# Pairwise bilinear interactions on eight cores: twelve raw weight slots, loads thirteen pairs ahead, seven result slots

## The chip, the cores and the metric

The kernel runs on the 8 cores of one Trainium2 chip. The time is the device time of the slowest core, in microseconds. The median of three runs of the kernel before is 341.03 us (340.77 to 342.69).

## The reference

There are 16 fields of 256 numbers for each of 4096 rows of the batch, and a weight matrix of 256 x 256 and a bias of 256 for each of the 120 pairs of fields (i < j). For every pair the kernel computes

```python
row_idx, col_idx = np.triu_indices(NUM_FIELDS, k=1)
p = emb_inputs[:, row_idx]
q = emb_inputs[:, col_idx]
out = jnp.einsum('bpe,pef->bpf', p, weight) * q + bias
```

All of it is float32.

## The kernel before

**Tiling.** Each core takes 512 rows of the batch. All 16 fields of these rows stay in the on-chip memory (`x_raw`, transposed: 128 partitions, 2 halves of the 256 numbers, 512 rows). The 120 pairs are computed one after the other in the order of the list `WALK`. In this text they are called pair 0 to pair 119 by their place in it. Pairs up to 83 go column by column, so that a new field is needed every few pairs: fields 5 to 15 are first used by pairs 10, 15, 21, 28, 35, 42, 49, 56, 63, 70 and 77. Pairs 84 to 119 need no new field, but new splits of fields that are there.

**Precision by splitting.** A float32 weight and a float32 field are each split into a high part (a cast, `w_hi`, `x_hi`) and the rest (`w_lo`, `x_lo`). A pair is 12 matmuls of 512 columns on TensorE (PE): two output halves, two input halves, and the three products low x high, high x low, high x high. They are summed in one of four PSUM slots of `xw`.

**Who does what.** VectorE (DVE) multiplies the sum of pair n with field j into a slot of `result` (L265), then does the splits that are listed beside that pair: the cast of a field (L239), the cast `w_hi` of the weights that are needed four pairs later (L223, for two pairs at a time, beside even pairs), and `x_lo` (L247), in this order. Field splits in the stretch of new fields stand beside pairs 5, 10, 16 and 23, and again from pair 80 on. GpSimd (POOL) makes `w_lo` from `w_raw` and `w_hi` (L302). ScalarE (ACT) adds the bias in place (L400). SyncE (SP) issues nearly all DMAs, in one queue: loads of weights (L171, two pairs or 512 KB each), loads of fields (L174, 512 KB) and one store of 512 KB for each pair (L186).

**What sets the order on SP.** Each load has a due number: a weight load for pairs n and n+1 has n - 1, a field one more than its first use. All loads that are due below `LOAD_LEAD` are issued before the first store. After that, ahead of the wait for the bias of pair n (L201), the loads with due number n + `LOAD_LEAD` are issued. A load of weights waits first until the slot that it overwrites has been split (`wait_w_split`). So loads and stores of different pairs lie behind each other in one queue.

**Slots.** `RAW_SLOTS` = 8 slots of raw weights, `WEIGHT_SLOTS` = 6 of split ones, `RESULT_SLOTS` = 9 results. With 9 result slots the multiplication of pair n waits until the store of pair n - 9 has landed (line 264). With four PSUM slots TensorE waits for the multiplication of pair n - 4. The last six pairs are handled in halves, and the last half in three chunks.

Of the kernel before, what the change touches and what calls it, by code (L numbers as in the profile page):

```python
# [32 lines left out]
FIRST_USE = [min(n for n, pair in enumerate(WALK) if field in pair) for field in range(FIELDS)]  # L33

DUO = 2
RAW_SLOTS = 8
WEIGHT_SLOTS = 6
SPLIT_SLOTS = 8
RESULT_SLOTS = 9
assert N % DUO == RAW_SLOTS % DUO == WEIGHT_SLOTS % DUO == 0  # L40

HEAD = RAW_SLOTS
W_PIECES = [(0, 1, slice(k, k + 1)) for k in range(HALVES)] + [(n, n + 1, ALL) for n in range(1, HEAD)]
HEAD_PIECES = len(W_PIECES)
W_PIECES += [(n, n + DUO, ALL) for n in range(HEAD, N, DUO)]
W_PIECES_DONE = [max(m for m, (a, b, _) in enumerate(W_PIECES) if a <= n < b) + 1 for n in range(N)]
DUO_SEMS = RAW_SLOTS // DUO

# [9 lines left out]
                 for row in range(LATE_ROWS, FIELDS - 1)]  # L60
HEAD_PAIRS = range(PSUM_SLOTS - 1, HEAD)
VECTOR_PIECES = sum(first < SPLIT_LEAD for first, _, _ in W_PIECES)
# [4 lines left out]
SECOND_LOADS = [(True, 3), (False, 6), (False, 7)]  # L67
W_LOADS = [(first - 1, False, m) for m, (first, _, _) in enumerate(W_PIECES) if first >= HEAD]
X_LOADS = [(min(FIRST_USE[j] + 1, FIRST_AS_ROW[j] - 1 if j < FIELDS - 1 else N), True, j)
           for j in range(HEAD_ROWS, FIELDS)]  # L70
LOADS = sorted(W_LOADS + X_LOADS)
LOAD_LEAD = 9

# [6 lines left out]
ALL_UNITS = UNITS + CHUNKS  # L82
CHUNK_SLOTS = [u % RESULT_SLOTS for u in range(len(UNITS), len(ALL_UNITS))]

# [10 lines left out]
def x_splits(n):  # L95

    return [row for row in range(1, FIELDS - 1)
            if (SPLIT_BESIDE[row] < 0 if n is None else SPLIT_BESIDE[row] == n)]


def w_at(piece, slots):
    first, end, k = piece
    return slice(first % slots, first % slots + end - first), k


def stores_into(slot, units):
    return sum(u % RESULT_SLOTS == slot for u in range(units))


def bilinear_interactions(nc, x_first, x, w_first, w_head, weight, bias, out):  # L110
    with ExitStack() as ctx:
        def sb(name, shape, dt):
            return ctx.enter_context(nc.sbuf_tensor(name, shape, dt))

        def sem(name):
            return ctx.enter_context(nc.semaphore(name))

        w_raw = sb("w_raw", [P, RAW_SLOTS, HALVES, EMBED], F32)
        w_hi = sb("w_hi", [P, WEIGHT_SLOTS, HALVES, EMBED], F32R)
# [3 lines left out]
        x_lo = sb("x_lo", [P, SPLIT_SLOTS, HALVES, ROWS], F32R)  # L123
        result = sb("result", [P, RESULT_SLOTS, HALVES, ROWS], F32)
        bias_sb = sb("bias_sb", [P, N, HALVES], F32)
# [21 lines left out]
        last_chunk_biased = sem("last_chunk_biased")  # L147
        stored = [sem(f"stored{s}") for s in range(RESULT_SLOTS)]

# [4 lines left out]
        def wait_w_split(engine, n):  # L154

            if W_PIECES_DONE[n] <= VECTOR_PIECES:
                engine.wait_ge(vector_w_split, W_PIECES_DONE[n])
            else:
                engine.wait_ge(w_split, W_PIECES_DONE[n] - VECTOR_PIECES)

        @block.sync
        def _(sp):
            def load_pair(n):
                sp.dma_start(w_raw[:, n], w_head[n - 1]).then_inc(head_w_loaded[n + HALVES - 1], 16)

            def load_duo(m):
                first, end, k = W_PIECES[m]
                duo = m - HEAD_PIECES
                wait_w_split(sp, end - 1 - RAW_SLOTS)
                slots, _ = w_at(W_PIECES[m], RAW_SLOTS)  # L170
                sp.dma_start(w_raw[:, slots], weight[duo]).then_inc(duo_loaded[duo % DUO_SEMS], 16)  # L171

            def load_field(field):
                sp.dma_start(x_raw[:, field], x[field - 1]).then_inc(x_loaded[field - 1], 16)  # L174

            def load(loads):
                for _, is_field, index in loads:
                    if is_field:
                        load_field(index)
                    else:  # L180
                        load_duo(index)

            def store(u):
                n, halves, rows = ALL_UNITS[u]
                slot = u % RESULT_SLOTS
                sp.dma_start(out[OUT_INDEX[n], :, halves, rows], result[:, slot, halves, rows]  # L186
                             ).then_inc(stored[slot], 16)

            for k in range(HALVES):
                sp.dma_start(x_raw[:, 0, k], x_first[k]).then_inc(first_field_loaded[k], 16)  # L190
            for is_field, index in FIRST_LOADS:
                load_field(index) if is_field else load_pair(index)
            sp.dma_start(bias_sb[:], bias).then_inc(bias_loaded, 16)
            for is_field, index in SECOND_LOADS:
                load_field(index) if is_field else load_pair(index)
            load(due for due in LOADS if due[0] < LOAD_LEAD)

            for u, (n, halves, _) in enumerate(UNITS):
                if halves.start == 0:
                    load(due for due in LOADS if due[0] == n + LOAD_LEAD)  # L200
                sp.wait_ge(biased, u + 1)  # L201
                store(u)


            for c in range(len(CHUNKS) - 1):
                sp.wait_ge(chunk_biased, c + 1)
                store(len(UNITS) + c)

            late = [slot for slot in range(RESULT_SLOTS) if slot not in CHUNK_SLOTS] + CHUNK_SLOTS
            for slot in late:  # L210
                sp.wait_ge(stored[slot], 16 * stores_into(slot, len(ALL_UNITS)))

        @block.vector
        def _(dve):
            def make_w_hi(m):
                if m < HEAD_PIECES:
                    dve.wait_ge(head_w_loaded[m], 16)  # L217
                else:
                    duo = m - HEAD_PIECES
                    dve.wait_ge(duo_loaded[duo % DUO_SEMS], 16 * (duo // DUO_SEMS + 1))  # L220
                raw, k = w_at(W_PIECES[m], RAW_SLOTS)
                split, _ = w_at(W_PIECES[m], WEIGHT_SLOTS)
                nc.vector.tensor_copy(w_hi[:, split, k], w_raw[:, raw, k]).then_inc(w_hi_made, 1)  # L223
# [13 lines left out]
            def make_x_hi(row):  # L237
                dve.wait_ge(x_loaded[row - 1], 16)
                nc.vector.tensor_copy(x_hi[:, row % SPLIT_SLOTS], x_raw[:, row]).then_inc(x_hi_made, 1)  # L239
# [18 lines left out]
            for u, (n, halves, rows) in enumerate(UNITS):  # L258
# [11 lines left out]
                for row in x_splits(n):  # L270
                    if row >= HEAD_ROWS:
                        make_x_hi(row)
                if n < HEAD:
                    for row in x_splits(n):
                        make_x_lo(row)
                for m in w_splits(n):
                    make_w_hi(m)
                if n >= HEAD:
                    for row in x_splits(n):
# [176 lines left out]
```

## Time and profile before

| | us |
|---|---|
| median of three runs | 341.03 |
| the profiled execution | 340.33 |
| its span, slowest core (cores 1 and 7) | 338.8 |
| PE busy | 332.1 |
| DVE busy | 212.1 |
| ACT busy | 167.3 |
| POOL busy | 148.5 |

The span runs from the first to the last instruction of a core. The execution is 1.5 us longer than the span of its slowest core. The spans of the eight cores lie between 337.7 and 338.8 us. The granted clock is 1.00 on nearly all of them (0.997 and 0.999 on two). The 103.19 MB that one core moves are 305 GB/s on average over the span.

### The profile page before, as it was taken

To read this page: it belongs to the slowest core of one execution; us is meant where nothing else is said; L and a number is where in the kernel's file an instruction comes from. 1 tells how busy PE (TensorE), PEld (TensorE's weight loads), DVE (VectorE), ACT (ScalarE), POOL (GpSimd) and SP (SyncE) were. 2 spreads that over 40 slices of the span, in tenths; PEclk is the share of its full clock that TensorE was granted. 3 is DMA by queue.
4 is the path that set the end of the run, shared out by engine and by line. 5 is a ranking of instruction groups with operands and counts; after the bars stand their busy time and mean duration, and the time that the engine had idled before them with its cause. 6 is when DMAs were issued, how large, how long until landed. Compare 5 with 4: busy or idle time off the path is not lost.

```text
span 338.8 us, 4704 instructions; the slowest of 8 cores (337.7 to 338.8 us)
## 1 busy us (share of the span) xinstructions
PE 332.1 (98%) x1471; PEld 273.8 (81%) x1471; DVE 212.1 (63%) x226; ACT 167.3 (49%) x251; POOL 148.5 (44%) x64
## 2 busy tenths in 40 slices
PE   7999999999999999999999999999999999999995
PEld 4788888888888888888888888888888888888884
DVE  2978766566555555556565555558776776668643
ACT  3276454544444555544444555444445554544554
POOL 0145445444453525344453535345444645365510
PEclk9999999999999999999999999999999999999998
DMA  7999999999999999999999999999999989989565
GB/s 169 307 320 341 304 357 312 354 290 369 296 355 298 358 313 341 341 310 342 307 335 325 338 325 337 341 277 297 275 284 284 301 301 287 285 275 310 206 248 173
DMA packets 30408, 103.19 MB, mean 305 GB/s; under 512 B 3376, under 2 KB 4144, under 8 KB 30384
## 3 DMA queue, kind: packets, MB, share of 16 engines
q1 hardware_dynamic: 29952, 102.57, 94.7%
q10 hardware_dynamic: 432, 0.33, 0.5%
q8 instruction: 12, 0.20, 0.3%
q14 instruction: 12, 0.10, 0.1%
HBM read 39.97 MB, written 62.91 MB: 304 GB/s over the span
## 4 chain that ended last, share of the span: by engine, by line
PE 96%; DMA 2%; DVE 1%; issue 0%; ACTq 0%; DVEq 0%
PE xw L316 96%; DMA w_raw<-w_first 2%; DVE w_lo L229 0%; DVE w_hi L223 0%; ACTq L383 0%; DVE x_lo L234 0%; DVE result L288 0%; DVE result L293 0%; DVEq L226 0%; DVEq L292 0%; DVEq L291 0%; DVEq L287 0%; DVEq L286 0%; DVEq L217 0%
## 5 line engine op out<-in xcount | busy, mean ns | idle before, releaser
L400 ACT ACTIVATE result<-result,bias_sb 128x512 f32<-128x512 f32 x239 | 160.8, 719 | 158.7 <-DVE result L265 155.7
L302 POOL TENSOR_TENSOR w_lo<-w_raw,w_hi 128x1024 fp32r<-128x1024 f32 (+1 forms) x60 | 148.3, 2472 | 174.2 <-DVE w_hi L223 174.2
L265 DVE TENSOR_TENSOR result<-xw,x_raw 128x1024 f32<-128x1024 f32 (+1 forms) x125 | 147.1, 1177 | 114.9 <-PE xw L316 113.4
L316 PE MATMUL xw<-x_hi,w_hi 128*128 128x512 f32 (+1 forms) x484 | 184.9, 388 | 1.3 <-ACT x_hi L390 1.3
L316 PE MATMUL xw<-x_hi,w_lo 128*128 128x512 f32 (+1 forms) x484 | 184.9, 388 | 0.4 <-DVE w_lo L229 0.4
L316 PE MATMUL xw<-x_lo,w_hi 128*128 128x512 f32 (+1 forms) x484 | 184.9, 388 | 0.0
L316 PEld LDWEIGHTS xw<-x_hi,w_hi 128*128 128x128 f32 x484 | 90.7, 188 | 20.4 <-issue 2.1
L316 PEld LDWEIGHTS xw<-x_hi,w_lo 128*128 128x128 f32 x484 | 90.9, 188 | 19.5 <-issue 0.8
L316 PEld LDWEIGHTS xw<-x_lo,w_hi 128*128 128x128 f32 x484 | 90.8, 188 | 18.8
L223 DVE CAST w_hi<-w_raw 128x1024 fp32r<-128x1024 f32 (+2 forms) x65 | 42.4, 652 | 6.1 <-DMA w_raw<-w_first 6.1
L247 DVE TENSOR_TENSOR x_lo<-x_raw,x_hi 128x1024 fp32r<-128x1024 f32 x14 | 17.8, 1270 | 1.4 <-ACT x_hi L378 1.3
L239 DVE CAST x_hi<-x_raw 128x1024 fp32r<-128x1024 f32 x11 | 7.9, 718 | 0.0
L378 ACT ACTIVATE x_hi<-x_raw 128x512 fp32r<-128x512 f32 x6 | 3.4, 620 | 4.0 <-DMA x_raw<-x 4.0
L322 PE MATMUL xw<-const-bfloat16-1.0 128*128 128x256 bf16 x19 | 4.2, 418 | 1.1 <-PEq L420 1.1
L322 PEld LDWEIGHTS xw<-const-bfloat16-1.0 128*128 128x128 bf16 x19 | 2.7, 146 | 2.1 <-issue 1.1
L229 DVE TENSOR_TENSOR w_lo<-w_raw,w_hi 128x512 fp32r<-128x512 f32 (+1 forms) x5 | 2.9, 586 | 0.5
L390 ACT ACTIVATE x_hi<-x_raw 128x512 fp32r<-128x512 f32 x2 | 1.3, 632 | 3.2 <-DMA x_raw<-x_first 3.2
L386 ACT ACT_TABLE_LOAD x1 | 1.3, 1283 | 2.0 <-PEq L420 2.0
L288 DVE TENSOR_TENSOR result<-xw,x_raw 128x128 f32<-128x128 f32 (+1 forms) x3 | 1.0, 337 | 0.6 <-PE xw L316 0.6
L234 DVE TENSOR_TENSOR x_lo<-x_raw,x_hi 128x512 fp32r<-128x512 f32 x2 | 1.4, 684 | 0.0
L408 ACT ACTIVATE result<-result,bias_sb 128x256 f32<-128x256 f32 (+1 forms) x2 | 0.8, 440 | 0.0
L293 DVE TENSOR_SCALAR result<-result,bias_sb 128x128 f32<-128x128 f32 x1 | 0.3, 287 | 0.2 <-DVE result L288 0.2
(5 smaller groups left out, 0.6 us busy)
## 6 DMA issues: line engine op xcount, KB each, us to landing
out<-result SPq DMA_DIRECT2D x114, 512.0 KB, 11.6
w_raw<-weight SPq DMA_DIRECT2D x56, 512.0 KB, 12.4
x_raw<-x SPq DMA_DIRECT2D x15, 512.0 KB, 12.9
out<-result SPq DMA_DIRECT2D x11, 256.0 KB, 2.7
w_raw<-w_head SPq DMA_DIRECT2D x7, 256.0 KB, 9.0
x_raw<-x_first SPq DMA_DIRECT2D x2, 256.0 KB, 4.8
w_raw<-w_first ACTq DMA_DIRECT2D x2, 128.0 KB, 4.9
out<-result SPq DMA_DIRECT2D x1, 128.0 KB, 2.9
```

The source lines that it names most:

```text
L223: nc.vector.tensor_copy(w_hi[:, split, k], w_raw[:, raw, k]).then_inc(w_hi_made, 1)
L229: nc.vector.tensor_tensor(w_lo[:, split, k], w_raw[:, raw, k], w_hi[:, split, k].bitcast(F32), ALU.subtract).then_inc(vector_w_split, 1)
L234: nc.vector.tensor_tensor(x_lo[:, 0, k], x_raw[:, 0, k], x_hi[:, 0, k].bitcast(F32), ALU.subtract).then_inc(first_x_split, 1)
L239: nc.vector.tensor_copy(x_hi[:, row % SPLIT_SLOTS], x_raw[:, row]).then_inc(x_hi_made, 1)
L247: nc.vector.tensor_tensor(x_lo[:, slot], x_raw[:, row], x_hi[:, slot].bitcast(F32), ALU.subtract).then_inc(x_split, 1)
L265: nc.vector.tensor_tensor(result[:, u % RESULT_SLOTS, halves, rows], xw[:, u % PSUM_SLOTS, halves, rows], x_raw[:, j, halves, rows], ALU.m ...
L302: nc.gpsimd.tensor_tensor(w_lo[:, split, k], w_raw[:, raw, k], w_hi[:, split, k].bitcast(F32), ALU.subtract).then_inc(w_split, 1)
L316: done = nc.tensor.matmul(xw[:, u % PSUM_SLOTS, half, rows], w[:, n % WEIGHT_SLOTS, k, f], xs[:, row, k, rows], start=start and t == 0, st ...
L322: nc.tensor.matmul(xw[:, PSUM_SLOTS - 1, 0, 0:WARM_COLUMNS], ones[:, 0:P], ones, start=True, stop=True)
L378: made = nc.scalar.activation(x_hi[:, row % SPLIT_SLOTS, k], x_raw[:, row, k], ACT_IDENTITY)
L386: nc.scalar.activation(table[:], nc.const_aps.tensor(0.0, [P, 1], F32), ACT_IDENTITY)
L400: added = nc.scalar.activation(result[:, u % RESULT_SLOTS, half, rows], result[:, u % RESULT_SLOTS, half, rows], ACT_IDENTITY, bias=bias_s ...
```

## The change

Four weight slots more and two result slots less, which takes the same memory (a weight slot is 2 KB of a partition, a result slot 4 KB). The loads are issued four pairs earlier, and those of fields too. The first eight pairs are still loaded one by one. Loads into slots that nobody has used yet wait for nothing. The semaphores for weight loads are six in place of four.

```diff
-RAW_SLOTS = 8
+RAW_SLOTS = 12
 WEIGHT_SLOTS = 6
 SPLIT_SLOTS = 8
-RESULT_SLOTS = 9
+RESULT_SLOTS = 7
...
-HEAD = RAW_SLOTS
+HEAD = 8
...
-LOAD_LEAD = 9
+LOAD_LEAD = 13
...
             def load_duo(m):
                 first, end, k = W_PIECES[m]
                 duo = m - HEAD_PIECES
-                wait_w_split(sp, end - 1 - RAW_SLOTS)
+                if end > RAW_SLOTS:
+                    wait_w_split(sp, end - 1 - RAW_SLOTS)
                 slots, _ = w_at(W_PIECES[m], RAW_SLOTS)
```

On SP, from the load of field 4 to the store of pair 5 (`out<-result` is a store, `w_raw<-weight` the weights of two pairs, `x_raw<-x` a field), before:

```order
L174 DMA x_raw<-x 128x1024
L171 DMA w_raw<-weight 128x1024 [waits vector_w_split] x2
L186 DMA out<-result 128x1024 [waits biased] x2
L171 DMA w_raw<-weight 128x1024 [waits w_split]
L174 DMA x_raw<-x 128x1024
L186 DMA out<-result 128x1024 [waits biased] x2
L171 DMA w_raw<-weight 128x1024 [waits w_split]
L186 DMA out<-result 128x1024 [waits biased] x2
```

and in the changed kernel, from the same load to the store of pair 5:

```order
L175 DMA x_raw<-x 128x1024
L172 DMA w_raw<-weight 128x1024 x2
L172 DMA w_raw<-weight 128x1024 [waits vector_w_split]
L175 DMA x_raw<-x 128x1024
L172 DMA w_raw<-weight 128x1024 [waits vector_w_split]
L187 DMA out<-result 128x1024 [waits biased] x2
L172 DMA w_raw<-weight 128x1024 [waits w_split]
L187 DMA out<-result 128x1024 [waits biased]
L175 DMA x_raw<-x 128x1024
L187 DMA out<-result 128x1024 [waits biased]
L172 DMA w_raw<-weight 128x1024 [waits w_split]
L187 DMA out<-result 128x1024 [waits biased] x2
```

Ahead of the first store there are now five of these transfers in place of two, and ahead of the fourth store (pair 3) ten in place of seven. Later it is the same: ahead of the store of pair n stand the loads that are due up to n + 13 in place of n + 9. That is two weight loads more, and a field too where one is due among those four numbers (for pairs 3, 9 and 51 it is, with the due numbers 16, 22 and 64).

On DVE, around the multiplication of pair 10 (the third row before and now, which waits for `x_loaded5`), before:

```order
L223 CAST w_hi<-w_raw 128x1024 [waits duo_loaded2]
L265 TENSOR_TENSOR result<-xw,x_raw 128x1024 [waits summed,stored0]
L265 TENSOR_TENSOR result<-xw,x_raw 128x1024 [waits summed,x_loaded5,stored1]
L239 CAST x_hi<-x_raw 128x1024 [waits x_loaded4]
L223 CAST w_hi<-w_raw 128x1024 [waits duo_loaded3]
L247 TENSOR_TENSOR x_lo<-x_raw,x_hi 128x1024 [waits x_hi_made]
```

and in the changed kernel:

```order
L224 CAST w_hi<-w_raw 128x1024 [waits duo_loaded2]
L266 TENSOR_TENSOR result<-xw,x_raw 128x1024 [waits summed,stored2]
L266 TENSOR_TENSOR result<-xw,x_raw 128x1024 [waits summed,x_loaded5,stored3]
L240 CAST x_hi<-x_raw 128x1024 [waits x_loaded4]
L224 CAST w_hi<-w_raw 128x1024 [waits duo_loaded3]
L248 TENSOR_TENSOR x_lo<-x_raw,x_hi 128x1024 [waits x_hi_made]
```

The work behind it is in the same order. What moved is the store that is waited for: that of pair 3 (slot 3) in place of that of pair 1.

## Rows read from the trace of the kernel before

**Rows 1.** The page: its first line, and busy time by engine.
```profile
span 338.8 us, 4704 instructions; the slowest of 8 cores (337.7 to 338.8 us)
...
PE 332.1 (98%) x1471; PEld 273.8 (81%) x1471; DVE 212.1 (63%) x226; ACT 167.3 (49%) x251; POOL 148.5 (44%) x64
```
**Rows 2.** The page: shares of the chain that ended last.
```profile
PE 96%; DMA 2%; DVE 1%; issue 0%; ACTq 0%; DVEq 0%
```
**Rows 3.** Stretches, core 7: length, busy by engine, clock, DMA share, GB/s.
```profile
40.00:70.00 30.00, 30.00 (x134) 24.86 (x133) 19.95 (x21) 14.80 (x23) 16.09 (x6) 1.00 1.04 332
...
250.00:280.00 30.00, 30.00 (x134) 24.86 (x133) 22.01 (x23) 14.80 (x23) 14.91 (x6) 1.00 0.96 298
```
**Rows 4.** DMAs issued from 45 to 60 us, core 7: KB, median us to landing.
```profile
out<-result SPq DMA_DIRECT2D x6, 512.0 KB, 13.9
w_raw<-weight SPq DMA_DIRECT2D x3, 512.0 KB, 14.0
```
**Rows 5.** The same from 220 to 250 us.
```profile
out<-result SPq DMA_DIRECT2D x11, 512.0 KB, 6.0
```
**Rows 6.** Chain of waits, core 7, in time: start us, us, what.
```profile
12.51 0.70 DVE w_lo L229
13.21 0.14 issue
13.35 321.90 PE xw L316 x1428
```
**Rows 7.** Timeline, core 7, multiplication of pair 10 to pair 14: start us, us, what.
```profile
38.36 1.23 DVE L265 TENSOR_TENSOR result<-xw,x_raw 128x1024 f32<-128x1024 f32 x1 [1.56 <-PE xw L316]
...
40.93 3.25 POOL L302 TENSOR_TENSOR w_lo<-w_raw,w_hi 128x1024 fp32r<-128x1024 f32 x1 [3.78 <-DVE w_hi L223]
...
46.11 0.39 PE L316 MATMUL xw<-x_hi,w_lo 128*128 128x512 f32 x1
```
**Rows 8.** Store of pair 5, core 7: when it is issued, us to landing.
```profile
L186 SPq DMA_DIRECT2D out<-result x1: 332/332/332, 28.9 to 28.9; - x1
...
DMA to landing us min/median/max: 12.4/12.4/12.4
```
**Rows 9.** Timeline, core 5, multiplication of pair 16 to pair 20.
```profile
54.28 1.23 DVE L265 TENSOR_TENSOR result<-xw,x_raw 128x1024 f32<-128x1024 f32 x1 [1.43 <-PE xw L316]
...
56.86 3.25 POOL L302 TENSOR_TENSOR w_lo<-w_raw,w_hi 128x1024 fp32r<-128x1024 f32 x1 [3.64 <-DVE w_hi L223]
...
62.11 0.39 PE L316 MATMUL xw<-x_hi,w_lo 128*128 128x512 f32 x1
```
**Rows 10.** Store of pair 11, core 5: when it is issued, us to landing.
```profile
L186 SPq DMA_DIRECT2D out<-result x1: 333/333/333, 44.5 to 44.5; - x1
...
DMA to landing us min/median/max: 13.9/13.9/13.9
```
**Rows 11.** Timeline, core 7, multiplication of pair 58 to pair 62.
```profile
168.85 1.23 DVE L265 TENSOR_TENSOR result<-xw,x_raw 128x1024 f32<-128x1024 f32 x1 [1.50 <-PE xw L316]
...
170.82 2.40 POOL L302 TENSOR_TENSOR w_lo<-w_raw,w_hi 128x1024 fp32r<-128x1024 f32 x1 [2.97 <-DVE w_hi L223]
...
176.67 0.39 PE L316 MATMUL xw<-x_hi,w_lo 128*128 128x512 f32 x1
```
**Rows 12.** Store of pair 53, core 7: when it is issued, us to landing.
```profile
L186 SPq DMA_DIRECT2D out<-result x1: 332/332/332, 158.0 to 158.0; - x1
...
DMA to landing us min/median/max: 13.3/13.3/13.3
```
**Rows 13.** Spans and granted clock of two cores.
```profile
core 5: 338.4 us, clock 1.000
...
core 7: 338.8 us, clock 1.000
```
**Rows 14.** Stretches again, core 7, columns as in Rows 3.
```profile
100.00:130.00 30.00, 30.00 (x134) 24.82 (x134) 16.48 (x16) 14.80 (x24) 14.40 (x6) 1.00 1.04 316
...
190.00:220.00 30.00, 30.00 (x134) 24.82 (x134) 17.07 (x17) 14.81 (x23) 12.23 (x6) 1.00 1.03 336
```

## The prediction

> **What bounds the kernel now.** I read the page first. TensorE is busy for 332.1 of 338.8 us [rows 1], and the chain of work that ended last is TensorE for 96% [rows 2]. Then the stretches: TensorE is busy for the whole of each, 30.00 of 30.00 us [rows 3]. From 13.35 us on the chain is one unbroken row of matmuls, 321.9 us long [rows 6]. Before it lies the first loading and splitting, and behind it some 3.5 us of last results. So there is no stall for an earlier load to take away. TensorE has never waited for a weight since 13.35 us. The loads ahead of that point keep their places in the queue, so the start stays as it is. The change can only cost or do nothing, unless it shortens the matmuls, and the clock is at 1.00 already [rows 3].
>
> The second resource is the DMA queue. From 40 to 70 us its engines are busy all the time (share 1.04) at 332 GB/s, and the rates are 316 and 336 GB/s in the other stretches with new fields [rows 3, 14]. A store takes 13.9 us to land there and a load 14.0 us [rows 4]. When the last field is in, the share falls below 1 (0.96 at 298 GB/s) and a store takes 6.0 us [rows 3, 5]. The reader should see in this that most of the 14 us is standing in line: loads and stores take equally long, and both get quick when less is asked for. The change puts more into this line.
>
> **What the change does, part by part.**
>
> Loads four pairs earlier. Every store of the full stretch now has two more weight loads ahead of it, and a field too where one is due: 1.0 or 1.6 MB. At 332 GB/s [rows 3] that is 3.2 or 4.7 us of later landing. This holds as long as the line never runs empty, which it doesn't up to about 220 us. I take the bytes to leave the line in the order of issue and at the old rate. A store with three transfers more ahead of it then lands when the third transfer behind it landed before. That needs no rate: it is read off the trace. For pair 3 the third transfer behind it is the store of pair 5, for pair 9 that of pair 11, for pair 51 that of pair 53 (a weight load and two stores each).
>
> Seven result slots. The multiplication of pair n now waits for the store of pair n - 7. This wait is what can cost. Queued behind it on VectorE are the field cast, the cast `w_hi` of the weights of four pairs later, and `x_lo`. Behind `w_hi` GpSimd waits to make `w_lo`, and behind that TensorE waits to start the pair.
>
> - Pair 10, core 7. The store of pair 3 lands with the old place of pair 5: 28.9 + 12.4 = 41.3 us [rows 8]. The multiplication began at 38.36 [rows 7], so it is 2.9 us late. What it can afford: GpSimd ended the weights of pair 14 at 40.93 + 3.25 = 44.18, and TensorE took them at 46.11 [rows 7], 1.93 us later. About 0.14 of this is needed to pass the word on [rows 6], which leaves 1.8. TensorE stalls for 2.9 - 1.8 = 1.1 us.
> - Pair 16, core 5. The store of pair 9 lands at 44.5 + 13.9 = 58.4 [rows 10]. The multiplication began at 54.28 [rows 9], so it is 4.1 us late. The weights of pair 20 were ready at 56.86 + 3.25 = 60.11 and taken at 62.11 [rows 9]: 2.00, less 0.14, is 1.86. TensorE stalls for 2.3 us, counted from the old times.
> - Pair 58, core 7. The store of pair 51 lands at 158.0 + 13.3 = 171.3 [rows 12], against 168.85 [rows 11]: 2.5 us late. But beside this pair no field is split, so GpSimd takes 2.40 us and not 3.25 and begins earlier. It ended at 173.22, and TensorE came at 176.67 [rows 11]: 3.45, less 0.14, is 3.3. No stall, with 0.8 us to spare.
>
> Stalls at different places don't add up. A stall moves all later dates of TensorE back, while the line of transfers, always full, goes on by its own clock. So the later stores are less late by as much. What a core loses is its largest excess: 1.1 us on core 7 and 2.3 us on core 5. The other cores run by the same order with lines of similar length, and I take them to lie between or near these two.
>
> More raw slots, six semaphores, loads without a wait. The load into a slot waits for the split of the same pair as before (the slot count and the lead both grew by four), so SP waits no longer than now. The loads without a wait come before anything that depends on them. I cost all this at nothing; the cover is that SP has long waits for the bias anyway. The four-slot PSUM ring would allow a multiplication to be about 7 us late (three pairs of 2.72 us, less its own 1.23), so it does not bind. In the last stretch stores land soon after issue [rows 5], and seven slots are 19 us of matmuls. Nothing is lost there, and nothing gained, since TensorE sets the end.
>
> **The sum.** Core 5: 338.4 [rows 13] + 2.3 = 340.7. Core 7: 338.8 [rows 13] + 1.1 = 339.9. The slowest goes from 338.8 to 340.7, or +1.9. Against the profiled execution that is 340.33 + 1.9 = 342.2; against the median of the runs, 341.03 + 1.9 = 342.9. The two differ by the run to run spread only; I forecast 342.5, and take 341.5 to 343.8 as the range of this case. I chose core 5's term over core 7's because the slowest core counts.
>
> Two rules of the Trainium skill bear on this, and the sum above does not use them. "DMA: Bandwidth & Descriptors", rules for kernel authors, says to issue a DMA early and wait for it late, as its fixed cost is then overlapped. By that rule the larger lead is free and the time stays at 340.3. The row of 13.9 us to landing speaks against it here, as what is early for a load is late for the store behind it. The same page gives about 358 GB/s per core as the limit of the memory (its specifications). At that rate the three transfers would be an estimated 4.4 us and not 4.7, the stall some 0.3 us smaller, and the time 342.2.
>
> **Rivals.**
>
> *The line doesn't push back (no loss).* If stores pass loads in the DMA engines, since one reads the memory and the other writes it, stores would land as now. Seven slots are 7 x 2.72 = 19.0 us, and a store has landed about 13.9 + 2.7 us after its multiplication began (13.9 is the median of [rows 4]; the 2.7 is the multiplication and the bias). That leaves over 2 us. Against it: both kinds take equally long [rows 4]. It gives 340.3 to 341.0. Chance 0.2.
>
> *A deeper line is also a slower one (clearly slower).* The line would hold about 4 us more of transfers. If this cost rate, each later store would be later still, and the places from pair 30 to 60 would decide, where now 0.8 us is to spare on core 7. Over the 120 us from 40 to 160 us a loss of 1.7% is 2.0 us, which uses up the 0.8 and exceeds the 1.1 that is lost anyway. From there it decides. With 3.3%, which is within what the stretches differ by now (316 to 336 GB/s [rows 14]), it is 4 us, and the loss is 2.5 + 4.0 - 3.3 = 3.2 us on core 7. With 1 us more, as between core 7 and core 5 at the early places, the slowest core loses 4.2: 344.5 us. For it speaks that the line is at its limit; against it that loads come in the same mix. Chance 0.22.
>
> *Faster.* Only if the matmuls run shorter with another pattern of transfers, or if the early loads smooth the line; no row shows a matmul that waits for either. 340.3 less at most 2: chance 0.03.
>
> **How the numbers follow.** The forecast case, 341.5 to 343.8, has 0.55; no loss 0.2; slower line 0.22; faster 0.03. The range 340.6 to 345.0 holds the forecast case, some two thirds of the second, and over half of the third: about 0.8. A measurement of this kernel can tell 0.5%, or 1.7 us, from no change, so the border is 342.7. Faster by more has 0.03. Within it are the no loss case (0.2) and a good half of the forecast case (0.3): 0.5. Slower by more has the rest of the forecast case (0.25) and the slower line (0.22): 0.47.
>
> **What would show it.** Right: VectorE's multiplications wait for stores in some tens of places between pairs 7 and 66, up to 3 or 4 us each, and none after. The median of a store from 45 to 60 us to landing is 17 to 19 us, not 13.9. TensorE has its only new idle time at pairs 14 and 20, released by `w_lo` of GpSimd, 1 to 3 us in all. Wrong: stores that land after 14 us as before (no push-back); a rate of the full stretch that is below 325 GB/s, with TensorE idle around pairs 34 to 62 (a slower line); or idle time at the start, before 13 us.

## The result

The changed kernel is slower by 1.04%: the ratio of its runs to those of the kernel before is 1.0104 (95% interval 1.0076 to 1.0132), which is 344.6 us against 341.08. The median of its four runs is 345.22; one of them was disturbed on two cores and is not in the ratio. The range of the prediction (340.6 to 345.0) holds the time by the ratio, near its upper end; the forecast of 342.5 was 2 us too low, and the time lies above the forecast case (341.5 to 343.8). On two later occasions, on two chips, the same kernel was 0.48% (0.28 to 0.67) and 0.25% (0.13 to 0.37) slower. So the direction is certain and the size belongs partly to the occasion.

The profiled execution took 344.07 us, with a span of 342.5 us. The page of the changed kernel, which is to be held against [rows 1, 2]:

```profile
span 342.5 us, 4702 instructions; the slowest of 8 cores (339.8 to 342.5 us)
...
PE 333.8 (97%) x1471; PEld 274.2 (80%) x1471; DVE 211.7 (62%) x226; ACT 166.6 (49%) x251; POOL 148.3 (43%) x64
...
PE 84%; DMA 8%; POOL 2%; ACT 1%; issue 1%; SPq 1%; DVE 1%; DVEq 0%; ACTq 0%; POOLq 0%
```

The chain that ended last was TensorE for 96% and is now 84%. A DMA stands in it with 8%, and in the list by line 5% are stores (`out<-result`). The chain no longer goes along TensorE alone: it crosses to VectorE's wait for a store and back.

Where the wait is shows in the list of waits of the slowest core, core 4 (who waits, for what: us in total, times, longest):

```profile
DVE result L266 <- DMA out<-result: 76.0, 59, 3.0
DVE result L266 <- PE xw L317: 41.7, 43, 2.8
...
PE xw L317 <- POOL w_lo L303: 2.6, 2, 2.0
```

The kernel before has no wait of VectorE for a store at all. Now there are 59. But only 2.6 us in two places (ahead of pairs 14 and 70) reach TensorE through GpSimd. On core 0 it is 2.9 us in three places, ahead of pairs 12, 14 and 20:

```profile
PE xw L317 <- POOL w_lo L303: 2.9, 3, 1.5
```

The store of pair 3 took 12.1 us to land on core 4 in the kernel before and takes 17.1 us now, 5.0 us more (first before, then the changed kernel):

```profile
DMA to landing us min/median/max: 12.1/12.1/12.1
```

```profile
DMA to landing us min/median/max: 17.1/17.1/17.1
```

The transfers issued from 45 to 60 us took this long on core 4 (KB, median us to landing). The stores had taken 15.1 us on that core before; the 13.9 us in [rows 4] are those of core 7, which now has 15.9:

```profile
out<-result SPq DMA_DIRECT2D x5, 512.0 KB, 17.5
w_raw<-weight SPq DMA_DIRECT2D x3, 512.0 KB, 16.8
```

The place is the one of [rows 7], on another core. The multiplication of pair 10 on core 4 before, and then the timeline of core 4 in the changed kernel from that multiplication to the start of pair 14:

```profile
37.77 1.22 DVE L265 TENSOR_TENSOR result<-xw,x_raw 128x1024 f32<-128x1024 f32 x1 [1.56 <-PE xw L316]
```

```profile
41.52 1.23 DVE L266 TENSOR_TENSOR result<-xw,x_raw 128x1024 f32<-128x1024 f32 x1 [2.27 <-DMA out<-result]
...
42.66 0.68 DVE L240 CAST x_hi<-x_raw 128x1024 fp32r<-128x1024 f32 x1
...
43.26 0.68 DVE L224 CAST w_hi<-w_raw 128x1024 fp32r<-128x1024 f32 x1
...
43.86 1.22 DVE L248 TENSOR_TENSOR x_lo<-x_raw,x_hi 128x1024 fp32r<-128x1024 f32 x1
...
44.09 3.21 POOL L303 TENSOR_TENSOR w_lo<-w_raw,w_hi 128x1024 fp32r<-128x1024 f32 x1 [4.61 <-DVE w_hi L224]
...
47.44 0.47 PE L317 MATMUL xw<-x_hi,w_lo 128*128 128x512 f32 x1 [1.96 <-POOL w_lo L303]
```

VectorE sat idle for 2.27 us until the store had landed, and the multiplication began 3.75 us later than before. The cast of the weights and GpSimd, which ended at 47.30, came as much later, and TensorE was idle for 1.96 us. In the kernel before GpSimd was done 1.93 us ahead of TensorE in [rows 7], so about half of the delay was covered.

There is a second loss behind it that no step of the prediction has. The rows of TensorE on core 4 after that pause, and the granted clock (the third number from the end in the stretches):

```profile
48.23 0.63 PE L317 MATMUL xw<-x_hi,w_lo 128*128 128x512 f32 x1
48.66 0.63 PE L317 MATMUL xw<-x_lo,w_hi 128*128 128x512 f32 x1
...
51.22 0.57 PE L317 MATMUL xw<-x_lo,w_hi 128*128 128x512 f32 x1
51.62 0.39 PE L317 MATMUL xw<-x_hi,w_hi 128*128 128x512 f32 x1
```

```profile
47.00:48.00 1.00, 0.56 (x3) 0.50 (x4) 1.00 (x2) 1.00 (x3) 0.30 (x1) 1.00 0.98 221
48.00:52.00 4.00, 4.00 (x12) 3.15 (x11) 1.50 (x2) 1.91 (x4) 2.37 (x1) 0.57 1.04 327
52.00:60.00 8.00, 8.00 (x37) 6.61 (x36) 3.89 (x4) 3.29 (x6) 2.40 (x1) 1.00 1.04 338
```

From 48.2 to 51.6 us the matmuls start 0.43 us apart in place of 0.23: TensorE runs at the lower of its two levels, 1.2 GHz. It had been idle for 1.96 us just before. From 47.44 to 51.62 us eleven matmuls took 4.2 us in place of 2.5, which is 1.7 us lost. So the stall cost core 4 nearly twice its length. This happened on core 4 alone: on core 5 TensorE was idle for 1.78 us at the same place, and the granted clock behind it stayed at 1.00. Nor does the clock explain the other runs of this comparison: in the one of 345.61 us the slowest core took 344.1 us with a mean granted clock of 1.000.

### The profile page after: what moved, and what is told of

Its sections match the earlier page's. It is cut to its first block, busy times and chain, and to the rows that moved or that the text cites. A ratio compares the mean times of both kernels' runs of the same rounds, so it can differ in the third digit from the quotient of the medians.

```text
span 342.5 us, 4702 instructions; the slowest of 8 cores (339.8 to 342.5 us)
## 1 busy us (share of the span) xinstructions
PE 333.8 (97%) x1471; PEld 274.2 (80%) x1471; DVE 211.7 (62%) x226; ACT 166.6 (49%) x251; POOL 148.3 (43%) x64
## 4 chain that ended last, share of the span: by engine, by line
PE 84%; DMA 8%; POOL 2%; ACT 1%; issue 1%; SPq 1%; DVE 1%; DVEq 0%; ACTq 0%; POOLq 0%
PE xw L317 84%; DMA out<-result 5%; DMA bias_sb<-bias 3%; POOL w_lo L303 2%; ACT result L401 1%; SPq L164 1%; DVE w_hi L224 0%; DVE result L266 0%; ACT x_hi L379 0%; SPq L175 0%; SPq L191 0%; DVE x_hi L240 0%; DVE result L289 0%; DVE result L294 0%; DVE x_lo L248 0%
```

## The experiments

All times are against the kernel before, run on the same chip beside them. The theory was that two halves are needed: loads further ahead lengthen the line that a store stands in, and seven result slots make VectorE wait for it; this costs only where weights and a field are split beside the same pair (10 and 16). The rivals were that seven slots are too few by themselves, that the longer line costs by itself, and that every wait for a store costs.

**One half at a time: the slots.** There was no memory for twelve raw slots and nine result slots, so room was made by leaving out a part of the computation: TensorE reads `x_hi` where it read `x_lo`, so the product high x low is missing from the sums, and `x_lo` needs two slots. VectorE still makes it. First a control, with seven slots:

```diff
-        x_lo = sb("x_lo", [P, SPLIT_SLOTS, HALVES, ROWS], F32R)
+        x_lo = sb("x_lo", [P, 2, HALVES, ROWS], F32R)
...
-                nc.vector.tensor_tensor(x_lo[:, slot], x_raw[:, row], x_hi[:, slot].bitcast(F32),
+                nc.vector.tensor_tensor(x_lo[:, row % 2], x_raw[:, row], x_hi[:, slot].bitcast(F32),
...
-                            done = products(u, half, k, [(w_lo, x_hi), (w_hi, x_lo), (w_hi, x_hi)],
+                            done = products(u, half, k, [(w_lo, x_hi), (w_hi, x_hi), (w_hi, x_hi)],
```

> A control for the next run. The changed kernel with one part of the computation altered: the third product reads x_hi in place of x_lo, so x_lo needs two slots in place of eight and 24 KB of a partition come free. VectorE still makes x_lo, at the same place and in the same time, and all waits stay. Both theories: as the changed kernel, some 3 to 4 us over the kernel before (344 to 345.5 us), with TensorE idle ahead of pairs 14 and 20 on GpSimd's w_lo and VectorE waiting for stores for 70 to 90 us in all. If it is within 1 us of the kernel before, the altered read matters and the next run tells nothing.

Measured: ratio 1.0045 (1.0027 to 1.0063), a loss of 1.4 us. That is less than the expected 344 us or more, which went by the first comparison, but clearly a loss, and the same as that of the unaltered kernel on that chip later (1.0048). So leaving the product out does not change the loss. Then with nine slots:

```diff
-RESULT_SLOTS = 7
+RESULT_SLOTS = 9
```

> The control with nine result slots in place of seven: the lead of 13 and the twelve raw slots stay. Theory A (the wait for a store seven pairs back): no multiplication waits for a store, TensorE has no new idle time, and the time is that of the kernel before, 340.5 to 341.5 us. Theory B (a longer line of transfers costs by itself, by its lower rate or by memory traffic beside the matmuls): the time stays at 343 us or more. Either way the rate of the line from 45 to 160 us tells if the depth of the line lowers it: about 320 GB/s if it does, 328 if the waits did.

Measured: ratio 0.999 (0.997 to 1.0009). The loss is gone, and there is no wait for a store in the list of waits. The line stayed long. Stores from 45 to 60 us (16.5 to 19.3 us on the eight cores), and the stretch from 45 to 160 us (its last number is the rate):

```profile
out<-result SPq DMA_DIRECT2D x5, 512.0 KB, 17.7
```

```profile
45.00:160.00 115.00, 115.00 (x509) 95.24 (x508) 68.11 (x68) 57.12 (x86) 51.65 (x22) 1.00 1.04 325
```

TensorE is busy for 115.00 of 115.00 us with stores that take 17.7 us. A long line costs nothing if nobody waits for it. That rules out the rival of the longer line by itself. The rate lies between the two that were expected (320 and 328), so depth lowers it a little: at this lead without waits by about 1%.

**The other half: the lead.**

```diff
-LOAD_LEAD = 13
+LOAD_LEAD = 9
```

> The changed kernel with its lead set back from 13 to 9: seven result slots, twelve raw slots, six semaphores. Theory A: a store lands after some 14 us again, which is inside of what seven slots allow by 1.1 to 1.7 us on most cores and beyond it by under 1 us at a few places; TensorE is not held up, 340.5 to 341.5 us. A rival (seven slots are too few by themselves, whatever the lead): 343 us or more, with TensorE idle ahead of pair 14. The rate of the line should be 326 to 330 GB/s if depth is what lowers it.

Measured: ratio 1.0001 (0.9991 to 1.0011). Seven slots alone cost nothing either. The stores landed after 13.9 us on the slowest core (median, 45 to 60 us), where the kernel before has 13.9 to 15.4 on its cores. In the list of waits of that core no multiplication waits for a store. Both halves are needed.

**How much lead.** With a lead of 11:

```diff
-LOAD_LEAD = 13
+LOAD_LEAD = 11
```

> The changed kernel with a lead of 11 in place of 13. Ahead of a store stands one weight load more than in the kernel before, and a field where one is due among the next two numbers; for pair 3 no field is (16 is beyond 14), for pair 9 none (22 is beyond 20). So stores of pairs 3 and 9 land 1.6 us later than before and not 4.7. Theory A: the multiplications of pairs 10 and 16 are up to 1.5 us late, less than the 1.8 us that the weights behind them can afford on nearly all cores: no loss or up to 0.4 us. If the loss goes with the lead in proportion, half of the changed kernel's.

Measured: ratio 1.0001 (0.9986 to 1.0015), TensorE busy for 115.00 of 115.00 us. VectorE waits for stores all the same:

```profile
DVE result L266 <- DMA out<-result: 42.7, 36, 2.1
```

36 waits and 42.7 us, and not a microsecond of them reaches the end. The loss doesn't go with the lead in proportion; it begins when what the weights can afford is used up.

**Fields alone back to the old lead,** weights thirteen ahead:

```diff
-X_LOADS = [(min(FIRST_USE[j] + 1, FIRST_AS_ROW[j] - 1 if j < FIELDS - 1 else N), True, j)
+FIELD_DELAY = 4
+X_LOADS = [(min(FIRST_USE[j] + 1, FIRST_AS_ROW[j] - 1 if j < FIELDS - 1 else N) + FIELD_DELAY * (j > HEAD_ROWS), True, j)
```

> The changed kernel with fields 5 to 15 loaded with the old lead of 9, weights with 13. Ahead of the stores of pairs 3 and 9 stand two transfers more than before in place of three, so they land some 1.6 us earlier than in the changed kernel. Theory A: the multiplications of pairs 10 and 16 are late by 1.5 to 2.5 us in place of 3.5 to 4.5, and TensorE is held up for 0 to 1 us: 341 to 342.3 us, with what is left ahead of pairs 14 or 20. If the time stays at 344 or more, the early fields are not what tips the balance.

Measured: ratio 1.0016 (1.0006 to 1.0027), 0.5 us, or 340.9 us, just under the expected 341 to 342.3. Loading the fields later takes away about two thirds of the loss that the changed kernel has on this chip (1.0048). The run moves all eleven fields; that those ahead of the stores of pairs 3 and 9 count most is argued from the places of the stalls. What is left is 1.0 us in one place (`PE xw <- POOL w_lo`) on the slowest core.

**Fewer slots at the old lead.**

```diff
-RESULT_SLOTS = 7
+RESULT_SLOTS = 6
...
-LOAD_LEAD = 13
+LOAD_LEAD = 9
```

> Lead of 9 as before and only six result slots. One slot less than seven is 2.72 us less for a store; by the trace of the kernel before the multiplications of pairs 10 and 16 would then be 1.0 and 1.2 us late on core 7 and 1.7 and 2.1 us on core 5, against some 1.8 us that can be afforded. Theory A: VectorE waits for stores in dozens of places, but the time is only 0 to 0.6 us over the kernel before. A rival (every wait of VectorE for a store costs, as it delays all that stands behind): 2 us or more over.

Measured: ratio 0.9998 (0.998 to 1.0017), with a median 0.4 us above. On the slowest core VectorE waits 25 times for stores, 44.4 us, and TensorE 0.5 us in one place:

```profile
DVE result L266 <- DMA out<-result: 44.4, 25, 3.4
PE xw L317 <- POOL w_lo L303: 0.5, 1, 0.5
```

So the working from the old trace (late by 1.0 to 2.1 us at pairs 10 and 16, some 1.8 affordable) gave about the right size for another combination of lead and slots too (TensorE was idle for 0.2 to 0.5 us on four of the cores), and a wait for a store doesn't cost as such.

**The changed kernel again.**

> The changed kernel itself, unaltered, beside the runs that follow. In its first trace the line of transfers moved 319 to 322 GB/s from 45 to 160 us on every core where the kernel before moved 329, and the loss was 3.5 us; in the control with the altered read (seven slots, lead 13) it moved 325 to 327 and the loss was 1.5 us. Theory A1 (the lower rate belongs to that occasion, not to the kernel): here the rate is 325 or more and the time 1.2 to 2.5 us over the kernel before. Theory A2 (reading x_lo in place of x_hi, as the true kernel does, slows the line): 319 to 322 GB/s again and 3 to 4 us over.

Measured: ratio 1.0048 (1.0028 to 1.0067), a median 1.5 us above. On the slowest core:

```profile
DVE result L266 <- DMA out<-result: 72.0, 57, 2.9
...
PE xw L317 <- POOL w_lo L303: 1.6, 2, 0.9
```

Two stalls of TensorE, ahead of pair 14 (0.71 us idle) and pair 20. The line moved 323 GB/s from 45 to 160 us on that core, against 320 in the first trace, and reading `x_lo` does not slow it: the other cores had up to 327.

**A third time.**

> The changed kernel once more, unaltered, for its spread from occasion to occasion: it was 1.04% over the kernel before in the first comparison, where its line moved 319 to 322 GB/s from 45 to 160 us, and 0.48% over in the second, with 323 to 328. If the rate of the line sets the loss, the two go together again: with 325 or more 1.2 to 2.2 us over, in between in between, with 320 or less 3 us or more. If the loss is large with a quick line, or small with a slow one, the rate is not what tells the two occasions apart.

Measured: ratio 1.0025 (1.0013 to 1.0037), 0.9 us. The stretch from 45 to 160 us on the slowest core, first in the first trace and then in this one:

```profile
45.00:160.00 115.00, 113.04 (x493) 93.11 (x492) 67.39 (x68) 55.73 (x84) 51.54 (x22) 0.99 1.04 320
```

```profile
45.00:160.00 115.00, 113.99 (x502) 93.81 (x501) 67.42 (x68) 56.24 (x85) 52.60 (x22) 1.00 1.04 324
```

The three occasions order as expected: 320, 323 and 324 GB/s go with 1.04, 0.48 and 0.25%. Between the last two the rate hardly differs, so it is not all; there the loss at pair 20 was nearly absent (one core of eight had 0.3 us). The expected 1.2 to 2.2 us was missed on the low side.

**Casting the weights first,** beside the pairs with a field to split:

```diff
-                for row in x_splits(n):
-                    if row >= HEAD_ROWS:
-                        make_x_hi(row)
...
                 for m in w_splits(n):
                     make_w_hi(m)
+                if n >= HEAD:
+                    for row in x_splits(n):
+                        if row >= HEAD_ROWS:
+                            make_x_hi(row)
```

> The changed kernel with one change of order on VectorE: beside pairs 10, 16 and 23, and from 80 on, the cast of the weights goes ahead of the cast of the field. That gives the weights of pairs 14 and 20 about 0.6 us, and 0.85 us more if GpSimd is no longer slowed by the split beside it (3.25 us before, 2.40 elsewhere). Theory A: the stalls ahead of pairs 14 and 20 shrink by 0.6 to 1.4 us each; on most cores nothing is left, and the time is 0 to 0.8 us over the kernel before. If the multiplications' lateness acts through something else than GpSimd's w_lo (PSUM slots, x_lo), it stays as the changed kernel, 1.2 us or more over.

Measured: ratio 1.0028 (1.0016 to 1.004), 1.0 us by the ratio against 1.6 of the changed kernel on the same chip; the intervals overlap, and the expected 0 to 0.8 us was just missed. The stall changed its cause. On core 2, from the multiplication of pair 10 on:

```profile
40.37 1.23 DVE L266 TENSOR_TENSOR result<-xw,x_raw 128x1024 f32<-128x1024 f32 x1 [1.89 <-DMA out<-result]
...
42.34 2.71 POOL L306 TENSOR_TENSOR w_lo<-w_raw,w_hi 128x1024 fp32r<-128x1024 f32 x1 [4.23 <-DVE w_hi L224]
42.91 3.23 DVE L248 TENSOR_TENSOR x_lo<-x_raw,x_hi 128x1024 fp32r<-128x1024 f32 x1
```

GpSimd needs 2.71 us and not 3.25, and the weights are ready in time. But now it is VectorE that is slowed beside it: `x_lo` takes 3.23 us where it took 1.22, and TensorE waits for `x_lo` (0.8 us on this core). Whichever of the two started first kept the other back.

**Splitting the fields beside odd pairs.**

```diff
-SPLIT_BESIDE = [first - SPLIT_LEAD for first in FIRST_AS_ROW[:LATE_ROWS]]
+SPLIT_BESIDE = [first - SPLIT_LEAD - (first in (14, 20)) for first in FIRST_AS_ROW[:LATE_ROWS]]
```

> The changed kernel with the splits of fields 4 and 5 one pair earlier, beside pairs 9 and 15 (odd pairs, which have no weights to cast) in place of 10 and 16. In the trace of the changed kernel TensorE lost 0.3 to 1.2 us ahead of pair 14 and up to 1.1 ahead of pair 20, on GpSimd's w_lo; with the casts in the other order it lost nearly as much on VectorE's x_lo, which then took 3.23 us beside GpSimd in place of 1.22. Theory A (the late store costs only where weight and field splits come together): GpSimd takes 2.4 us for the weights of pairs 14 and 20 and ends 1.4 us earlier, x_lo is done ahead of it, and the loss of 1.6 us falls to 0 to 0.5 us, though the waits for stores stay as many. If the lateness of the stores costs as such, the loss stays above 1.2 us.

Measured: ratio 1.0026 (0.9998 to 1.0053): unclear, and no better than the unaltered changed kernel had on this chip at another time (1.0025). So no gain in time is shown. The trace says more than the time. Seven of the eight cores have no stall of TensorE on `w_lo` or `x_lo`, with spans of 337.8 to 339.0 us, which is the kernel before. Core 7 for one:

```profile
DVE result L266 <- DMA out<-result: 44.3, 38, 2.3
```

Core 0 alone took 340.6 us, with 1.3 us of idle TensorE in three places (ahead of pairs 28, 30 and 50), and the slowest core makes the time:

```profile
DVE result L266 <- DMA out<-result: 77.2, 64, 3.0
...
PE xw L317 <- POOL w_lo L303: 1.3, 3, 0.7
```

So pairs 10 and 16 were indeed the places on most cores. On core 0 the theory that only they cost does not hold: GpSimd made the weights of pairs 28, 30 and 50 in 2.40 us, with no field split beside them, and they were late all the same. The change has nothing to win even with pairs 10 and 16 mended, and one core that is held up elsewhere is enough to lose.

**A line that is slower by force.** Into both kernels went 24 loads more of 96 KB, 3% of the traffic of that stretch:

```diff
+                if duo % 2 and duo < 2 * EXTRA:
+                    e = duo // 2
...
+                    sp.dma_start(x_raw[:, 0, e % 4 // 2, e % 2 * 256:e % 2 * 256 + 192],
+                                 x[0, :, 0, 0:192]).then_inc(extra_loaded[e % 4], 16)
                 sp.dma_start(w_raw[:, slots], weight[duo]).then_inc(duo_loaded[duo % DUO_SEMS], 16)
```

> The changed kernel with 24 loads more of 96 KB, one ahead of every second load of weights up to pair 103, into the place of field 0 that nobody reads any more: 3% more for the line to carry, to imitate the line that was 2 to 3% slower in the first trace of the changed kernel. If the larger loss there (4 us) came from the slower line: 343 us or more, 1.5 us or more above the changed kernel on the same chip, with new stalls of TensorE also between pairs 43 and 75. If not: as the changed kernel, 341.3 to 342.3.

> The same 24 loads in the kernel before (lead 9, nine result slots). All theories: a store lands later by up to 3 to 6 us at the end of the full stretch, which nine slots (24.5 us) allow; no wait for stores that costs, 340 to 340.8 us. If it is slower by over 1 us, the added traffic costs by itself and the run beside it tells nothing.

Measured: the changed kernel with them 1.0286 (1.0223 to 1.0348), 9.7 us, and the kernel before with them 1.0166 (1.0101 to 1.0232), 5.7 us. The first came as expected and more: on the slowest core TensorE waits nine times for `w_lo`, 7.2 us in all, and VectorE 73 times for stores. The second was expected to cost nothing and did cost. The list of waits of its slowest core tells why:

```profile
DVE w_hi L236 <- DMA w_raw<-weight: 65.1, 37, 4.4
```

With nine slots nobody waits for a store. But the loads stand in the same line, and a lead of nine pairs is too short for them when it slows: VectorE waits 37 times for weights. So this pair of runs does not isolate the stores. What it shows is that both kernels stand close to an edge, the one before with its loads and the changed one with its stores, and that 3% more traffic pushes either over.

## Why the prediction came out as it did

- *TensorE bounds, nothing is to be won.* Right. No run with a longer lead was clearly faster than the kernel before.
- *The line pushes back: a store lands when the third transfer behind it landed.* Right to within half a microsecond at the first place: 41.3 us were forecast for the store of pair 3 on core 7, and its wait ended at 41.7 (the multiplication of pair 10 began at 41.75). At the second place the store came 1.2 us earlier than forecast: for that of pair 9 on core 5 58.4 us from [rows 10] were forecast, and it landed at 57.2. That core lost its time at pair 14 (1.78 us idle), a place that the prediction worked out for core 7 only, and nothing at pair 20. At the third place it was 2.1 us late: 171.3 us were forecast for the store of pair 51 on core 7, and it landed at 173.4. So single stores were forecast to within 1 or 2 us.
- *The chain behind the wait is w_hi, GpSimd, TensorE, at pairs 14 and 20.* Right, and shown from two sides (core 0 had a further stall at pair 12, 0.5 us): with the casts the other way round the wait moved to `x_lo`, and with the fields split elsewhere it vanished on seven cores.
- *No wait that costs after pair 20.* Missed by a little. On core 4 of the first trace TensorE was idle for 0.7 us more at about 202 us (pair 70), and for 0.4 us on core 3 at 130 us (pair 44); with 3.3 us affordable and 0.8 to spare by [rows 11, 12] it was close. The waits for stores themselves were to end at pair 66 and went on to pair 80 on core 4.
- *The sum: the largest excess, 2.3 us, at the old rate and clock.* This is the term that was mis-sized. The working itself holds on core 4, for which it was not done: in the kernel before the store of pair 5 landed there at 41.6 us, 3.9 us after the multiplication of pair 10 had begun, and less the 1.8 us that can be afforded this is 2.1 us at pair 14, where 1.96 were measured. But on core 4 the pieces were 2.0 us idle ahead of pair 14, 1.7 us at the lower clock right behind, and 0.7 us idle at 202 us: 4.4 of the 4.6 us by which its span grew (337.9 to 342.5). The clock was not in the sum at all. On core 0, where no slow matmuls followed its stalls, TensorE was idle for 2.9 us, and the span grew by 3.3. The old rate was assumed, and the line moved 320 GB/s where it had moved 327 or more. On the other two occasions, without the loss of clock, the sum (1.9) was too large by 0.3 and 1.0 us.
- *Rival: a deeper line is slower.* True in its premise and small in effect. With seven slots and a lead of 9 the slowest core had 329 GB/s from 45 to 160 us, with 11 it had 326, with 13 323 to 324, and with 13 and nine slots, where nobody waits, 325. That is 1% or so between 9 and 13. The 2 to 3% of the first comparison are more than this. There the prediction's own sign of this rival, a rate below 325 GB/s, was seen on all eight cores, but its second half, idle time around pairs 34 to 62, on core 3 alone. So the rival's 344.5 us is near the measured time by luck: on the slowest core the early place and the clock decided, and none between pairs 30 and 60. What made the line slow on that occasion is left open: the kernel before was timed beside it, but not traced at the same time.
- *The rule to issue early* (the Trainium skill, "DMA: Bandwidth & Descriptors", rules for kernel authors). For the loads by themselves it holds: thirteen pairs ahead with nine result slots cost nothing (0.999). The price comes through the stores of the same queue, as the row of 13.9 us had suggested, and only where seven slots make VectorE wait for them.
- *Chances.* 0.47 for slower by over 0.5%: the first comparison was, the second and the third were within it. The forecast case, 0.5 to 2.8 us above the 341.03 of the kernel before, holds the losses of the second and the third (1.6 and 0.9 us) and not the 3.5 us of the first.

## What to carry to other kernels

When loads and stores share one queue, a longer lead for the loads is a longer wait for the stores, by the bytes that are put ahead; take slots from the stores only after reading how many microseconds each store has left before its slot is wanted. Read this off the trace place by place, since the transfers that will be ahead have landing times there, and follow the wait through the engines to what each can afford: of the 59 waits of core 4 two mattered. Do this for every core, since the slowest one makes the time: it was core 4, and the sum had been worked out for cores 5 and 7. If a core's TensorE is brought to a halt of some 2 us, look at its clock behind the halt before taking the halt for the whole loss.

## What the runs showed of the hardware that was not expected

- After 1.96 us of idle time TensorE ran eight matmuls at 0.43 us each, at 1.2 GHz, though it had been busy without a gap for over 30 us before; after idle times of 0.7 us (ahead of pair 14 in the second trace, at 202 us in the first) its matmuls were 0.23 us apart again at once. The length of the pause alone does not decide it. In the changed kernel with 24 loads more, seven slow matmuls followed idle times of 1.85 us (core 7) and 2.13 us (core 0), and none followed 2.29, 2.53 and 2.79 us (cores 2, 4 and 6). What else decides is not shown.
- VectorE and GpSimd hold each other up when both subtract at the same time, `x_lo` on one and `w_lo` on the other: GpSimd 3.25 us in place of 2.40 when VectorE began shortly before it, and VectorE 3.23 in place of 1.22 when GpSimd did.
- The same kernel against the same partner differed by 1.04, 0.48 and 0.25% on three occasions, with intervals that don't all overlap. What sets the occasions apart is not shown.
